# A recommendation-attention kernel rewritten in 20-row steps, with part of the history transposed by VectorE and DMAs

## The diff under test

The kernel is written anew. Its parts:

- A step is 20 rows (1,000 items), 25 of them and a last one of 12 rows; the ring of history buffers has 6 slots. An item pair lies on one partition, so a history block is 125 items of 256 numbers, and a step has 8 of them. All loops are unrolled.
- In 10 of the 26 steps (5, 7, ..., 23) the history is transposed without TensorE: VectorE transposes 32x32 blocks (`flip_blocks`), 16 DMAs of 64 KB move the blocks to their partitions (`shuffle`, 8 issued by SyncE and 8 by GpSimd), and ScalarE spreads the query into the layout that the product needs (`spread_query`, 8 copies per step).
- Five columns per group (four heads and the interest) share one PSUM bank, one mask, one softmax and one transpose of probabilities; the normalisation is applied to the pooled rows.
- The second layer uses 64x64 weights on the four quarters of the array; the first layer writes one bank of both halves.
- ScalarE makes the masks, and GpSimd is left with constants, its DMAs and one power per block. Output blocks of 128 rows end inside steps 7, 13 and 20, and the last at the end.

The core of the diff:

```diff
-    GB = 8
-    GR = GB * S
-    TR = 2 * S
-    NK = GR // TR
-    QB = 4 * GB
-    QT = 4 * NK
-    NQ = B // QB
-    RING = 4
-    BB = B // P
-    SIDE = GB // 2 * S
-    PW = 48
-    WARM_UP = 14
-    STAY_WARM = 7
-    assert (C, A, HD, TR, NQ % RING, RING * QB) == (2, 64, 64, 100, 0, P)
...
+    T = 32
+    K = P // T
+    G = 4
+    J = 2
+    SJ = S // J
+    E = 5
+    E_LAST = 3
+    NF = B // (G * E)
+    NS = NF + 1
+    GB = G * E
+    B_LAST = B - NF * GB
+    W = E * S
+    SLOTS = C * J * G * T
+    RING = 6
+    NB = B // P - 1
+    ENDS = tuple(-(-(t + 1) * P // GB) for t in range(NB))
+    FIRST_Q = 2
+    TURNED_BY_DMA = tuple(range(5, NF, 2))
+    FROM_SP = 8
+    WARM_UP = 24
+    STAY_WARM = 5
...
+    LOGITS, SOFT, HEADS, FIRST, QBK = 5, 6, 7, 2, 3
...
+    TURNS = [(k, ab) for k in range(NS) if k not in TURNED_BY_DMA for ab in range(2)]
+    def turn_step(k, ab):
+        return k - 2 if ab == 0 and by_dma(k - 1) else k - 1
...
+        def shuffle(engine, n, first, last, landed):
+            x = dma_order(n)
+            engine.wait_ge(flipped, J * (x + 1))
+            if x == 0:
+                engine.wait_ge(qbk_done, 1)
+            if x >= 2:
+                engine.wait_ge(scores, n - 4 + 1)
+            for y in range(first, last):
+                i, j = y % K, y // K
+                engine.dma_start(hF[j * T:(j + 1) * T, x % 2, i * SLOTS:(i + 1) * SLOTS],
+                                 flip[i * T:(i + 1) * T, x % 2, j * SLOTS:(j + 1) * SLOTS]
+                                 ).then_inc(landed[x % 2], 16)
...
+            def load(n, ab):
+                parts, step_ = (P, E) if n < NF else (E_LAST * SJ, E_LAST)
+                at_least(sp, pool_done, n - RING + 1)
+                base = history[row_of(n) + 2 * ab * step_, 0:1, 0:1]
+                sp.dma_start(hist[0:parts, n % RING, 2 * ab:2 * ab + 2, :, :].rearrange("p g j d -> p g (j d)"),
+                             bass.AP(base.tensor, base.offset, [[J * D, parts], [step_ * S * D, 2], [1, J * D]])
+                             ).then_inc(ld_hist[n % RING][ab], 16)
...
-            def quad(q, k):
-                at_least(pool, logits, q - 1)
-                pool.tensor_copy(kq_quad[:, k % 2, :, :],
-                                 kq[:, :, bass.ds(q * P, P)]).then_inc(quad_kq, 1)
-                at_least(pool, log_masked, q - 1)
-                at_least(pool, din_masked, q - 1)
-                for m, own, other, n in ((mask_log, own_log, other_log, GB), (mask_din, own_din, other_din, GB // 2)):
-                    pool.tensor_tensor(m[:, k % 2, :].rearrange("p (e s) -> p e s", s=S),
-                                       other[:, :].unsqueeze(2).to_broadcast([P, n, S]),
-                                       own[:, bass.ds(q, 1), :].to_broadcast([P, n, S]),
-                                       ALU.add).then_inc(quad_masks, 1)
...
+            def turn(n, ab):
+                rows_ = per_set(n) * SJ
+                pe.wait_ge(ld_hist[n % RING][ab], 16 * (n // RING + 1))
+                at_least(pe, hT_ready, TURNS.index((n, ab)))
                 for c in range(C):
+                    for g in range(2):
+                        for j in range(J):
...
+                into = bank[FIRST + n % 3]
+                for i in range(2 * C):
+                    c = i % C
+                    if i >= C:
+                        pe.wait_ge(qhT_ready, 2 * n + (c if by_dma(n) else 1) + 1)
+                    for j in range(J):
+                        if by_dma(n):
+                            at = (dma_order(n) % 2 * K * SLOTS if i < C else 0) + (c * J + j) * G * T
+                            x = view(hF if i < C else qhT, at, [(T, G), (SLOTS, K), (1, T)])
+                        elif i < C:
+                            x = view(hT, (hT_slot(n) * C + c) * 4 * W + j * rows_, [(J * rows_, G), (1, rows_)])
+                        else:
+                            x = view(qhT, c * 4 * W + j * rows_, [(J * rows_, G), (1, rows_)])
+                        ins = mm(into[j * A:(j + 1) * A, 0:width], w1T[:, i, :], x, i == 0, i == 2 * C - 1)
...
-            def second_layer(q, k, r):
-                at_least(pe, h1_ready, 2 * q + r + 1)
-                mm(bank[4 + r][:, 0:GR], w2T[:, :], h1[:, r, :]).then_inc(layer2, 1)
...
+            def second_layer(n):
+                w = per_set(n) * S
+                at_least(pe, h1_ready, n + 1)
+                at_least(pe, h2_sum, n)
+                into = layer2_banks(n)
+                rows_ = w // J
+                for r in range(2):
+                    for j in range(J):
+                        side = slice(j * A, (j + 1) * A)
+                        ins = mm(bank[into[j]][r * A:(r + 1) * A, 0:w], w2T[side, :],
+                                 view(h1, r * rows_, [(2 * rows_, 2), (1, rows_)], A, j * A))
+                        if r == 1:
+                            ins.then_inc(layer2, 1)
...
+            def scores_of(n):
+                w = per_set(n) * S
+                at_least(pe, h2_ready, n + 1)
+                rows_ = w // J
+                for x in range(2):
+                    ins = mm(logit_view(n, x * A, A),
+                             (w3_x if n < NF else w3_last)[:, :, :].rearrange("p r m -> p (r m)"),
+                             view(h2, x * rows_, [(W, J), (1, rows_)]), False, True)
+                ins.then_inc(scores, 1)
...
+                done = [t for t in range(NB) if n == ENDS[t] + 2]
                 if here(0):
+                    first_layer(n)
+                if n == 0:
+                    prepare_heads(H - 1)
+                if here(2):
+                    turn_pooled(n - 2)
                 if here(1):
+                    turn_p(n - 1)
+                for k, ab in turns_in(n)[:1]:
+                    turn(k, ab)
+                if n == 0:
+                    turn_rows()
+                    prepare_bias()
+                    first_masks()
+                if n == 0:
+                    pe.wait_ge(kq_kept_a, 2 * H)
+                    pe.wait_ge(kq_kept_v, 2 * H)
+                if here(0):
+                    second_layer(n)
+                for t in done:
+                    pe.wait_ge(heads_ready, n - 1)
+                    block_values(t, bank[HEADS][:, D:2 * D], 0, P)
+                for k, ab in turns_in(n)[1:]:
+                    turn(k, ab)
+                if here(0):
+                    logits_of(n)
+                if n == 1:
+                    last_masks()
+                for t in done:
+                    pe.wait_ge(v_ready, t + 1)
+                    block_mix(t, bank[HEADS][:, D:2 * D])
+                if n == 3:
+                    mix_weights()
+                if n == 4:
+                    mix_biases()
                 if here(1):
+                    pool_rows(n - 1)
                 if here(0):
...
+            def spread_query(n, half):
+                if half == 0:
+                    act.wait_ge(qn_cleared, 1)
+                    if dma_order(n) > 0:
+                        act.wait_ge(qhT_ready, 2 * (n - 2) + 2)
+                pieces = [(e, i, max(e * SJ, i * T), min((e + 1) * SJ, (i + 1) * T))
+                          for e in range(E) for i in range(K) if max(e * SJ, i * T) < min((e + 1) * SJ, (i + 1) * T)]
+                for e, i, r0, r1 in pieces[:4] if half == 0 else pieces[4:]:
+                    ins = act.copy(view(query_n, i * G * T + r0 - i * T, [(K * G * T, C), (T, G), (1, r1 - r0)]),
+                                   view(qT, n * GB + e, [(B, C), (E, G), (0, r1 - r0)]))
+                ins.then_inc(qn_ready, 1)
...
+            def make_mask(n):
+                e, o = (E, other) if n < NF else (E_LAST, other_last)
+                act.wait_ge(own_ready, 1 if n < 2 else 2 if n < 4 else 3)
+                if n == 0:
+                    act.wait_ge(other_made, 2)
+                at_least(act, masked, n - 3)
+                for x in range(e):
+                    ins = act.activation(view(masks, n % 4 * W + x * SJ, [(e * SJ, J), (1, SJ)]), own[:, n, :, :],
+                                         ACT.Identity, bias=o[:, x:x + 1])
+                ins.then_inc(mask_made, 1)
...
+            def take_pooled(n):
+                act.wait_ge(pool_done, n + 1)
+                act.wait_ge(recips, n + 1)
+                act.activation(pooled[:, :], bank[SOFT][:, D:2 * D], ACT.Copy,
+                               scale=small[:, 4 + n % 2:5 + n % 2]).then_inc(pooled_kept, 1)
...
+            def flip_blocks(n, j):
+                x = dma_order(n)
+                if j == 0:
+                    for ab in range(2):
+                        dve.wait_ge(ld_hist[n % RING][ab], 16 * (n // RING + 1))
+                    if x >= 2:
+                        wait_shuffled(dve, TURNED_BY_DMA[x - 2])
+                dve.transpose(view(flip, x % 2 * K * SLOTS + j * G * T, [(J * G * T, C), (SLOTS, K), (1, G * T)]),
```

(132 more changed lines are left out.)

1217 lines of the change are left out of this document (605 added, 612 removed).

## The program it belongs to

```python
mask = history_mask.astype(bool)
qe = jnp.broadcast_to(query[:, None, :], history.shape)
act_in = jnp.concatenate([qe, history, qe - history, qe * history], axis=-1)
h = prelu(act_in @ W1.T + b1, a1)            # (512*50) x 1024 -> 64
h = prelu(h @ W2.T + b2, a2)                 # 64 -> 64
scores = jnp.where(mask, (h @ W3.T + b3)[..., 0], neg_inf)
interest = jnp.einsum('bs,bsd->bd', _softmax(scores), history)
q = (query @ Wq.T + bq).reshape(B, H, 1, HD)                       # H = 4, HD = 64
k = (history @ Wk.T + bk).reshape(B, S, H, HD).transpose(0, 2, 1, 3)
v = (history @ Wv.T + bv).reshape(B, S, H, HD).transpose(0, 2, 1, 3)
logits = jnp.where(mask[:, None, None, :], einsum(q, k) / 8, neg_inf)
mha = einsum(_softmax(logits), v).reshape(B, D) @ out_w.T + out_b
z = jnp.concatenate([interest, mha], axis=-1) @ Wo.T + bo
z = (z - mean(z)) * rsqrt(var(z) + 1e-05) * ln_w + ln_b
return prelu(z, ao)
```

## Baseline

| | before |
|---|---|
| median of 3 runs | 307.17 us (306.97 to 307.86) |
| span of the profiled execution | 306.4 us |
| TensorE matmul (PE) busy | 289.9 us, 95% |
| VectorE (DVE) busy | 192.0 us, 63% |
| ScalarE (ACT) busy | 111.8 us, 36% |
| GpSimd (POOL) busy | 71.4 us, 23% |
| chain that ended last | PE 77%, issue 9%, DMA 6%, POOL 3%, DVE 2%, ACT 1% |
| DMA moved | 29.84 MB, mean 97 GB/s |

### Profiler output for the unedited kernel

The page is one execution under the profiler, slowest core; times in us unless marked ns, Lnnn a source line. Parts: engine busy times, 40 slices in busy tenths (PEclk is TensorE's granted clock), DMA queues, the critical chain, the costliest instruction groups (busy, mean ns, idle before and its releaser), DMA issues.

```text
span 306.4 us, 6146 instructions
## 1 busy us (share of the span) xinstructions
PE 289.9 (95%) x2360; PEld 155.7 (51%) x2360; DVE 192.0 (63%) x411; ACT 111.8 (36%) x200; POOL 71.4 (23%) x103
## 2 busy tenths in 40 slices
PE   5669999999999999999999999999999999999993
PEld 4334355454545565554646464655555555635462
DVE  4735248667676765576858566776767655775523
ACT  3222844252525252523434333425252524323310
POOL 6100044020202030255302030285030300670000
PEclk9958999999999999999999999999999999999999
DMA  7977266034343334161626161443525250000000
GB/s 178 206 210 195 54 192 202 3 101 116 96 121 107 109 95 124 43 164 28 156 56 175 39 180 34 107 107 81 150 59 155 61 153 0 0 17 0 2 2 17
DMA packets 30446, 29.84 MB, mean 97 GB/s; under 512 B 2464, under 2 KB 30240, under 8 KB 30432
## 3 DMA queue, kind: packets, MB, share of 16 engines
q1 hardware_dynamic: 28976, 28.45, 35.3%
q0 software_dynamic: 272, 0.89, 0.9%
q10 hardware_dynamic: 1184, 0.30, 0.5%
HBM read 29.11 MB, written 0.52 MB: 97 GB/s over the span
## 4 chain that ended last, share of the span: by engine, by line
PE 77%; issue 9%; DMA 6%; POOL 3%; DVE 2%; ACT 1%; SPq 0%; POOLq 0%; DVEq 0%
PE psum L374 57%; PE psum L473 14%; DMA hist<-in_history_dram 6%; PE psum L561 3%; PE psum L535 2%; PE psum L542 2%; ACT kq L684 1%; POOL y L344 1%; DVE qhT L855 1%; DMA out_dram<-y 1%; POOL zn L335 0%; POOL zn L347 0%; SPq L231 0%; POOL zn L340 0%; POOL zn L338 0%
## 5 line engine op out<-in xcount | busy, mean ns | idle before, releaser
L855 DVE TENSOR_TENSOR qhT<-hT,qT 128x800 f32<-128x800 f32 x64 | 72.2, 1166 | 14.3 <-ACT hT L693 14.3
L693 ACT COPY hT<-psum 128x800 f32<-128x800 f32 x64 | 51.2, 828 | 74.6 <-PE psum L473 74.6
L473 PE MATMUL psum<-ident,hist 100*128 100x100 f32 x512 | 54.0, 255 | 5.3 <-DMA hist<-in_history_dram 5.3
L473 PEld LDWEIGHTS psum<-ident,hist 100*128 100x128 f32 x512 | 48.1, 143 | 13.5 <-DMA hist<-in_history_dram 6.9
L374 PE MATMUL psum<-hT,w1T 128*64 128x400 f32 x256 | 50.8, 519 | 0.7 <-DVE small L889 0.7
L374 PE MATMUL psum<-qhT,w1T 128*64 128x400 f32 x256 | 48.4, 499 | 0.0
L698 ACT ACTIVATE h<-psum,b_s 128x400 f32<-128x400 f32 x32 | 19.0, 594 | 78.9 <-PE psum L374 78.9
L302 POOL COPY kq_quad<-kq 128x256 f32 (+1 forms) x16 | 6.4, 398 | 136.2 <-PE psum L374 102.2
L861 DVE TENSOR_TENSOR h<-psum,u 128x400 f32<-128x400 f32 x32 | 18.4, 575 | 23.9 <-PE psum L374 23.0
L873 DVE SCALAR_TENSOR_TENSOR h<-h,columns_c 128x400 f32<-128x400 f32 x32 | 20.3, 635 | 17.5 <-ACT h L698 17.5
L374 PE MATMUL psum<-hist,p_w 100*32 100x256 f32 x512 | 30.9, 382 | 0.3 <-DVE p_w L913 0.3
(11 more groups left out here) (130 smaller groups left out, 271.1 us busy)
## 6 DMA issues: line engine op xcount, KB each, us to landing
hist<-in_history_dram SPq DMA_DIRECT2D x32, 800.0 KB
hist<-in_query_dram SPq DMA_DIRECT2D x1, 512.0 KB, 4.5
woT<-in_wo_t_dram SPq DMA_DIRECT2D x1, 512.0 KB, 11.7
rows_b<-in_rows_dram POOLq DMA_DIRECT2D x1, 384.0 KB, 8.6
out_dram<-y POOLq DMA_DIRECT2D x3, 128.0 KB, 2.1
w_n<-in_w_t_dram ACTq DMA_DIRECT2D x1, 256.0 KB, 7.1
wqT<-in_wq_t_dram SPq DMA_DIRECT2D x1, 256.0 KB, 6.4
hist<-in_wk_dram SPq DMA_DIRECT2D x1, 256.0 KB, 16.5
```

Source lines behind the costliest of these rows:

```text
L473: ins = pe.transpose(bank[2 * ab + c][:, t * TR:(t + 1) * TR], hist[0:TR, k, (2 * r + ab) * NK + t, c * P:(c + 1) * P], ident[0:TR, 0:TR])
L693: act.copy(view(hT, (((k % 2) * 2 + r) * C) * 2 * GR + ab * GR, [(2 * GR, C), (1, GR)]), psum[:, 2 * ab:2 * ab + 2, 0:GR]).then_inc(hT_rea ...
L855: dve.tensor_tensor(view(qhT, off, dims), view(hT, (k % 2) * 2 * C * 2 * GR + off, dims), qT[:, :, bass.ds(g * GB, GB)].unsqueeze(3).to_br ...
```

## On the chip

Faster: a run takes 13.7% less time than it did.

The changed kernel takes 265.55 us (median of 4 runs, 265.42 to 265.92) against 307.51 us before (306.97 to 308.08): a ratio of 0.863, with a 95% interval of 0.861 to 0.865. It lies within the forecast of 271 us (257 to 288). The profiled execution took 265.42 us and has a span of 263.6 us, so 42.8 us less span than before.

The account below looks back on a forecast made before the run. The prediction took TensorE to bound the kernel where the change acts. Its TensorE terms summed to minus 41 us, taken as minus 38; 307 - 38 + 5 (waits) - 3 (start and tail) = 271 us, range 257 to 288.

Parts of the forecast that it names:

- The transposes: History transposes on TensorE: columns fall from 51,200 to 31,200, so 54.0 us become 33, minus 21.
- The second layer: Second layer on TensorE: 28.5 us becomes 14 if four array quarters run at once, unchanged if two; minus 10 taken.
- Probabilities and pooled rows: Their transposes on TensorE fall from 96 to 52 and 64 to 52: 17.0 to 9.2 and 10.4 to 8.5, minus 10 together.
- Pooling and scores: TensorE columns: pooling loses 3,072 and the scores gain about 3,300, which cancel.
- Start and end: Start and tail of the kernel: 3 us come off because fewer groups of work are drained.
- The waits: Tighter chain within a step, TensorE waiting for VectorE and ScalarE around second layer and scores: 5 us added.
- The prediction's way to slower: Late shuffles stall TensorE 4 us or more in ten DMA-turned steps, strided operands slow VectorE: about 312 us; slower 0.07.
- The DMA ceiling: Two steps with shuffles move 3.1 MB in some 19 us, 163 GB/s, under the 203 GB/s reached when loaded.
- VectorE's block transposes: VectorE gains 20 block transposes of 1,024 elements a partition, 1.5 us each, 30 us in all.
- groups overlap: Groups overlap on TensorE, so the summed saving of minus 41 us is taken as minus 38.

## Review

### Why the prediction was right

**The main cause: TensorE was the bottleneck and has less to do.** Its busy time fell from 289.9 to 246.3 us, and the span with it from 306.4 to 263.6 us; idle time stayed at 17 us. The largest part is the history that TensorE no longer transposes: with the changed kernel's transposes all put back on TensorE it takes 288.94 us instead of 265.55 us, which is 23.4 of the 42 us. The second layer is next: with its 64-deep products made 128 deep, so that fewer run side by side, the changed kernel takes 273.90 us, 8.35 us more. With both undone it takes 289.82 us, so the two together are worth 24.3 us, and the other 17.7 us come from the rest of the rewriting. In the traces (18.1 us by the spans) 6.1 us of that lie in the start, 5.1 us in the end and 6.9 us in the body between them.

**The transposes: right in sign, mis-sized by a wait.** The prediction priced them by columns, 54.0 to 33 us, minus 21 us; the trace has 32.2 us. In elapsed time between the first and the last step they were worth more, 26.6 us, because a step that turns two halves of history also waits: both halves use the same two PSUM banks, and TensorE stands idle for 0.41 us until ScalarE has copied the first half out (a step of 9.45 us with two turns, 8.05 us with one). Then about 3.5 us came back at the end of the program (below), which leaves 23.4 us.

**The second layer: right within 2 us, but not on its own.** The prediction took minus 10 us, between all four quarters of the array at once and two. The group fell by 11.6 us, and undoing the packing costs 8.35 us. With all transposes back on TensorE as well, undoing the packing costs only 0.9 us (289.82 against 288.94 us), since the longer products then fill the wait for ScalarE's copy. So the two parts of the change need each other, and a sum of independent terms, as the prediction made it, would have been wrong by 7.5 us for a kernel with only the packed second layer.

**Probabilities and pooled rows: half of it.** Priced at minus 10 us, the transposes of both fell by 6.1 us. Those of the pooled rows grew, from 10.4 to 11.3 us, though there are 52 instead of 64: they come two at a time, and each such pair takes 0.44 us by the modelled ends, where four took 0.66 us.

**Pooling and scores do not cancel.** The prediction let 3,072 fewer columns in the one and 3,300 more in the other cancel. Pooling fell by 3.4 us and the scores rose by 7.9 us (8.7 to 16.6 us), because their columns do not have one price: by the prediction's way of counting, a column of the scores costs 2.6 to 2.7 ns in both kernels (8.7 us for 3,200, 16.6 us for 6,400), one of the pooling 1.9 to 2.1 ns (30.9 us for 16,384, 27.5 us for 13,312). This step failed, by 4.5 us in the unfavourable direction.

**Start and end: minus 3 us forecast, minus 8.0 us measured.** The start gave 6.2 us and the end 1.8 us. The first step is through the first layer at 21.8 us instead of 28.0 us. Before, TensorE waited until 13.9 and 20.05 us for the two halves of its first 1.6 MB of history; now it turns its first 1.0 MB at 11.5 and 14.3 us, both without a wait. Cutting the history loads of the kernel before so that 96 of the 100 partitions go in a DMA of their own brought the second half 2.0 us earlier and gave 2.5 us (304.83 against 307.29 us, ratio 0.992, 0.989 to 0.995). So faster arrival is a cause, shown for part of it. The clock is a second one, by estimate: in the kernel before TensorE sat idle for 2.4 us before 13.9 us and for 2.9 us before 20.05 us, and from 15 to 25 us it was granted 0.57 and then 0.50 of full speed; the changed kernel was granted 1.00. With transposes added to the kernel before to fill those waits, the granted clock was 1.00 there too, and from the arrival of the second half to the end of the first layer it took 2.8 us less, not counting added transposes that stood in its way. In the medians that run shows nothing (306.89 against 307.57 us, ratio 0.9995, 0.997 to 1.002), so this price is not shown in the time. That the clock matters is seen in the executions of the kernel before: nine with a mean granted clock of 0.993 or more have a median of 306.8 us, 24 others, at 0.977 to 0.989, one of 308.0 us. That the smaller first step gives a part is argued from the sizes and not tested. The prediction named only fewer groups of work to drain; for the end that was not tested, and in the start other things are what the runs show.

**The waits: 5 us forecast, about 3 us came.** From 40 to 240 us TensorE is idle for 4.0 us, in the kernel before for 0.8 us. The prediction's way to slower, shuffles of the DMA-turned steps that land too late (312 us), did not come up. Of one DMA-turned step the 16 DMAs are issued from 155.96 to 160.9 us, land at most 4.2 us after their issue, and the product that reads them starts at 170.07 us. VectorE never waited for them:

```profile
155.96 4.97 SPq L300 DMA_DIRECT2D hF<-flip  x8
```

```profile
170.07 1.22 DVE L1117 TENSOR_TENSOR qhT<-hF,query_n 128x1024 f32<-128x1024 f32 x1
```

**The DMA ceiling was misread.** The prediction took 203 GB/s as what the DMAs reach when loaded and saw 163 GB/s as near to it. The changed kernel loads at up to 396 GB/s (10 to 15 us). In the row with the 203 GB/s the DMAs were busy for only three quarters of the time, so it was no ceiling; and even where they were busy all the time (10 to 15 us) the kernel before moved only 227 GB/s. This misreading cost the forecast nothing, since it held the shuffles to fit. VectorE's block transposes were priced at 1.5 us and took 1.24 us.

**That the sum came so close is in part luck.** The prediction summed the groups to minus 41 us, and all of TensorE's groups together fell by 40.8 us. But those that it counted fell by 36.0 us only; two that it never named, the key projection (8.1 to 4.0 us) and the block values (8.4 to 4.9 us), fell by 7.6 us, and the small rest rose by 2.8 us. It then took off 3 us because groups overlap; the busy time fell by 43.6 us, so this correction had the wrong sign. For the work and the waits between the first and the last step the forecast comes to minus 33 us, and the trace has minus 34.8 us; start and end, with 5 us more than forecast, make most of the 5.5 us between 271 us and the measured 265.55 us.

### What to carry to other kernels

Where TensorE is busy for 98% of the steady stretch, count what leaves it, then look at the timeline between the two pieces of work that share a buffer: a removed piece can take a wait with it, and a packed piece can be worth nothing while it sits beside a wait. Test such parts one at a time and together, since here 23.4 and 8.35 us alone made 24.3 us together. Work that is regular but not arithmetic (a transpose) can go to VectorE and the DMAs if both have room and a full step of lead time.

### What the runs showed of the hardware that was not expected

- The end of the program: from the issue of the last store to the end of the span it is 2.2 us in the kernel before (with its loads cut or TensorE kept busy too: 2.2 us) and in both kernels with all transposes on TensorE, and 5.7 us in the three with the 160 shuffle DMAs, though that store lands within 1.8 us in all of them. The last issue in the changed kernel, whose span ends at 263.6 us, and in the one with all transposes on TensorE, whose span ends at 286.7 us:

```profile
257.90 0.39 SPq L343 DMA_DIRECT2D out_dram<-w_n  x1
```

```profile
284.55 0.38 SPq L343 DMA_DIRECT2D out_dram<-w_n  x1
```

  So the kernels that turn history by VectorE and DMA pay 3.5 us outside their steps. What runs in that time isn't in the trace. That the shuffles make it, and not the block transposes or the spreading of the query that come and go with them, is not shown, and whether their number or the 80 that GpSimd issues matter was not tried.
- A block transpose of 128 partitions by 1,024 float32 on VectorE takes 1.24 us, and a product of the same size 1.22 us: at this size the transpose costs about as much as the product.
- Loads of 100 partitions ran at a DMA busy share of 0.72 and 208 GB/s (15 to 20 us), those of 96 and 4 partitions at 1.06 and 299 GB/s. Over 8 to 22 us the gain was only from 212 to 242 GB/s at a full busy share, while 1 KB packets of 128-partition loads ran at 356 GB/s. From 16 to 19 us the loads of 96 and 4 partitions came near to that, 337 GB/s at a share of 1.04, and from 19 to 22 us they moved 227 GB/s at 1.13. So the packets are slow in some stretches and not in others; what slows them there stays open.
- TensorE's granted clock was 0.57 and 0.50 of full speed in 15 to 20 and 20 to 25 us in the kernel before (0.50 is 1.2 of 2.4 GHz), after a stretch (10 to 15 us) in which TensorE was busy for 2.64 of 5 us; with transposes added in its waits, busy for all of that stretch, it was 1.00. Eight history transposes took 1.60 us at the lower level and 0.91 us at the higher one.
